# Pairwise field interactions on one core: half of the unfolded groups' products by ScalarE and GpSimd, products in two half rings, output matmuls one at a time, another order at the start

## The diff under test

- In the in groups, units 0 and 2 are copied from PSUM by ScalarE into a ring of two buffers `stage`, and multiplied there by GpSimd. VectorE keeps units 1 and 3.
- `products` (3 groups deep) and `folds` (4 deep) give way to `firsts` (6 deep, units 0 and 2) and `seconds` (3 deep, units 1 and 3); a fold is written over `firsts`.
- The first in group stands fourth in a tile rather than seventh, and in groups are summed two groups later rather than one.
- The W matmuls go one at a time after eight groups rather than in pairs after four; the first three of the last tile stand in the loop as well.
- At the start the kernel columns `k` come by SyncE's queue, two quads by ScalarE's, and TensorE waits for the selector and the bias after the first group's terms and not before them. The ring of `x` has 4 buffers and no longer 5.

```diff
-X_RING = 5
+X_RING = 4
 TERM_RING = 3
-PRODUCT_RING = 3
-FOLD_RING = 4
+FIRST_RING = 6
+SECOND_RING = 3
+STAGE_RING = 2
-PHASES = [("quad", 1), ("quad", 2), ("quad", 3), ("in", 0), ("quad", 4), ("in", 1), ...
+PHASES = [("quad", 1), ("quad", 2), ("in", 0), ("quad", 3), ("quad", 4), ("in", 1), ...
+DMA_GROUPS = ()
+POOL_UNITS = [(g, i) for g in IN_GROUP for i in (0, 2)]
-VISITS = sorted((g + (3 if GROUPS[g][0] == "quad" else 1), [g]) for g in range(G))
+VISITS = sorted((g + (3 if GROUPS[g][0] == "quad" else 2), [g]) for g in range(G))
-Y_AT = {5: [(0, 0), (0, 1)], 6: [(0, 2), (0, 3)], 8: [(1, 0), (1, 1)], 11: [(1, 2), (1, 3)]}
+Y_AT = {27: [(0, 0)], 28: [(0, 1)], 29: [(0, 2)], 34: [(0, 3)], 35: [(1, 0)], 36: [(1, 1)], 37: [(1, 2)], 38: [(1, 3)]}
+        def home(t, g, i):
+            at = G * t + g
+            return (firsts[:, at % FIRST_RING], seconds[:, at % SECOND_RING])[i % 2][:, i // 2, :]
...
         @block.sync
+            load_k(0)
+            load_x(0, 1, None)
+            load_k(1)
+            load_x(0, 2, None)
+            load_k(2)
+            load_x(0, 0, None)
+            load_in(0, 0, None)
+            load_x(0, 3, None)
+            load_k(3)
...
         @block.tensor
-                if n >= TERM_RING:
-                    pe.wait_ge(products_ready, n - TERM_RING + 1)
+                wait_slot(t, g, i)      # staged for ScalarE's units, products_ready for VectorE's
...
-            pe.wait_ge(consts_landed, 32)
             for t in range(TILES):
                 for g in range(G):
                     wait_inputs(t, g)
                     for i in range(GROUP):
                         unit_terms(t, g, i)
+                    if (t, g) == (0, 0):
+                        pe.wait_ge(consts_landed, 32)
...
+            for g in SUM_ORDER[[a for a, groups in VISITS for _ in groups].index(G):]:
+                sum_group(last, g)
+            for k in range(BANKS):
+                if k == BANKS - 1:
+                    pe.wait_ge(sums_saved, BANKS * TILES)
+                    y_part(0, k, last_y[0]).then_inc(y_ready, 1)
+                mm = y_part(1, k, last_y[1])
...
         @block.gpsimd
+                        if by_pool(g, i):
...
+                            nc.gpsimd.tensor_tensor(home(t, g, i).rearrange("p (h b) -> p h b", h=2),
+                                                    stage[:, (done - 1) % STAGE_RING].rearrange("p (h b) -> p h b", h=2),
+                                                    factor(g, i), ALU.mult).then_inc(pool_products_ready, 1)
...
+                        nc.gpsimd.tensor_tensor(first, first, second, ALU.add).then_inc(folds_ready, 1)
...
         @block.scalar
+                nc.scalar.copy(stage[:, (done - 1) % STAGE_RING], terms[n % TERM_RING].rearrange("p h b -> p (h b)")
+                               ).then_inc(staged, 1)
...
+            act.dma_start(quad_x[:, 0], x_quads[0, 0]).then_inc(quad_landed[0], 16)
+            act.dma_start(sel_sb[:], sel).then_inc(consts_landed, 16)
+            act.dma_start(quad_x[:, 1], x_quads[0, 1]).then_inc(quad_landed[1], 16)
+            act.dma_start(bias_sb[:], bias).then_inc(consts_landed, 16)
```

More of the change, by code:

```diff
@@ L24 @@
 GROUP = 4
-X_RING = 5
+X_RING = 4
 TERM_RING = 3
-PRODUCT_RING = 3
-FOLD_RING = 4
+FIRST_RING = 6
+SECOND_RING = 3
+STAGE_RING = 2
 BANK_GROUPS = 8
 BANKS = 4
-PHASES = [("quad", 1), ("quad", 2), ("quad", 3), ("in", 0), ("quad", 4), ("in", 1), ("quad", 5), ("quad", 6),
+PHASES = [("quad", 1), ("quad", 2), ("in", 0), ("quad", 3), ("quad", 4), ("in", 1), ("quad", 5), ("quad", 6),
           ("in", 2), ("quad", 7)]
@@ L50, with how_folded, by_pool, units_by @@
 IN_UNITS = list(zip(EVEN_CHUNKS, ODD_CHUNKS))
-VISITS = sorted((g + (3 if GROUPS[g][0] == "quad" else 1), [g]) for g in range(G))
-Y_AT = {5: [(0, 0), (0, 1)], 6: [(0, 2), (0, 3)], 8: [(1, 0), (1, 1)], 11: [(1, 2), (1, 3)]}
+DMA_GROUPS = ()
+POOL_UNITS = [(g, i) for g in IN_GROUP for i in (0, 2)]
+VISITS = sorted((g + (3 if GROUPS[g][0] == "quad" else 2), [g]) for g in range(G))
+Y_AT = {27: [(0, 0)], 28: [(0, 1)], 29: [(0, 2)], 34: [(0, 3)], 35: [(1, 0)], 36: [(1, 1)], 37: [(1, 2)], 38: [(1, 3)]}
+SAVES = {10: 0, 18: 1, 25: 2, 33: 3}
+Y_SAVES = {34: 0, 38: 1}
 SUM_ORDER = [g for _, groups in VISITS for g in groups]
 LAST_UNFOLDED = (29, 30)
[L60 to L65, removed]
+def how_folded(t, g):
+    if GROUPS[g][0] == "in" or t == TILES - 1 and g in LAST_UNFOLDED:
+        return None
+    return "dma" if g in DMA_GROUPS else "pool"
+def by_pool(g, i):
+    return (g, i) in POOL_UNITS
+FOLDS = {how: [(t, g) for t in range(TILES) for g in range(G) if how_folded(t, g) == how] for how in ("pool", "dma")}
 def summed(t, g):
     return G * t + SUM_ORDER.index(g) + 1
+def units_by(pool, t, g, i):
+    per = sum(by_pool(h, j) == pool for h in range(G) for j in range(GROUP))
+    return per * t + sum(by_pool(h, j) == pool for h in range(G) for j in range(GROUP) if (h, j) <= (g, i))
 def pair_index(i, j):
@@ L135, in bass_pair_interactions @@
         inner_x = sb("inner_x", [128, GROUP, 2, COLS])
-        products = sb("products", [128, PRODUCT_RING, GROUP, 2, COLS])
-        folds = sb("folds", [128, FOLD_RING, 2, 2 * COLS])
+        firsts = sb("firsts", [128, FIRST_RING, 2, 2 * COLS])
+        seconds = sb("seconds", [128, SECOND_RING, 2, 2 * COLS])
+        stage = sb("stage", [128, STAGE_RING, 2 * COLS])
         pair_sums = sb("pair_sums", [128, BANKS, COLS])
@@ L154, in bass_pair_interactions @@
         terms_ready = sem("terms_ready")
+        staged = sem("staged")
         products_ready = sem("products_ready")
+        pool_products_ready = sem("pool_products_ready")
         folds_ready = sem("folds_ready")
+        dma_folds_landed = [sem(f"dma_folds_landed{i}") for i in range(2)]
         groups_summed = sem("groups_summed")
@@ L168, in wait_x, with wait_products, wait_folded, wait_home @@
             eng.wait_ge(x_landed[x_slot(t, v)], 16 * ((QUADS * t + v) // X_RING + 1))
+        def wait_products(eng, t, g):
+            eng.wait_ge(products_ready, units_by(False, t, g, GROUP))
+            if units_by(True, t, g, GROUP):
+                eng.wait_ge(pool_products_ready, units_by(True, t, g, GROUP))
+        def wait_folded(eng, t, g):
+            if how_folded(t, g) == "pool":
+                eng.wait_ge(folds_ready, FOLDS["pool"].index((t, g)) + 1)
+            else:
+                f = FOLDS["dma"].index((t, g))
+                eng.wait_ge(dma_folds_landed[f % 2], 16 * (f // 2 + 1))
+        def home(t, g, i):
+            at = G * t + g
+            return (firsts[:, at % FIRST_RING], seconds[:, at % SECOND_RING])[i % 2][:, i // 2, :]
+        def wait_home(eng, t, g, i):
+            before = G * t + g - (FIRST_RING, SECOND_RING)[i % 2]
+            if before >= 0:
+                if i % 2 and how_folded(*divmod(before, G)):
+                    wait_folded(eng, *divmod(before, G))
+                else:
+                    eng.wait_ge(groups_summed, summed(*divmod(before, G)))
+        def factor(g, i):
+            kind, a, u = GROUPS[g]
+            return inner_x[:, i] if kind == "in" else quad_x[:, u, i % 2, :].unsqueeze(1).to_broadcast([128, 2, COLS])
+        def wait_factor(eng, t, g):
+            kind, a, u = GROUPS[g]
+            if kind == "in":
+                eng.wait_ge(in_landed, 16 * (3 * t + a + 1))
+            else:
+                eng.wait_ge(quad_landed[u], 16 * (t + 1))
         block = ctx.enter_context(nc.Block())
@@ L173, in _, with load_k, load_x @@
         def _(sp):
-            def load_x(t, v, free):
+            def load_k(phase):
+                a = GROUP * 128 * sum(PHASE_GROUPS[:phase])
+                b = a + GROUP * 128 * PHASE_GROUPS[phase]
+                sp.dma_start(k_sb[:, a:b], k[:, a:b]).then_inc(k_landed[phase], 16)
+            def load_x(t, v, after):
                 if t == TILES:
                     return
-                if free:
-                    sp.wait_ge(terms_ready, free)
+                if after is not None:
+                    sp.wait_ge(terms_ready, N * after[0] + GROUP * (after[1] + 1))
@@ L179, in load_x, with load_quad, load_in @@
                 sp.dma_start(x_sb[:, x_slot(t, v)], x[t, v]).then_inc(x_landed[x_slot(t, v)], 16)
-            def load_quad(t, u, free):
+            def load_quad(t, u, after):
                 if t == TILES:
                     return
-                if free:
-                    sp.wait_ge(products_ready, free)
+                if after is not None:
+                    wait_products(sp, *after)
                 sp.dma_start(quad_x[:, u], x_quads[t, u]).then_inc(quad_landed[u], 16)
-            def load_in(t, g, free):
+            def load_in(t, g, after):
@@ L201, in _ @@
-            for u in range(3, QUADS - 1):
-                load_quad(0, u, 0)
+            load_k(0)
[7 more added lines that the diff above has]
+            load_k(3)
+            load_quad(0, 2, None)
+            load_k(4)
```

(113 more changed lines are left out.)

## What the kernel has to compute

```python
rows, cols = np.triu_indices(32, k=1)
p = feat_emb[:, rows, :]                            # 2048 x 496 x 64
q = feat_emb[:, cols, :]
pij = jnp.einsum('bpe,dpe,bpd->bp', p, kernel, q)   # 2048 x 496
return pij @ W.T + b                                # 2048 x 256
```

## Baseline

| | before |
|---|---|
| median of 3 runs | 643.44 us |
| the profiled execution, its time | 644.43 us |
| its span in the profile | 642.1 us |
| TensorE (PE) busy | 629.1 us, 98% |
| VectorE (DVE) busy | 571.0 us, 89% |
| GpSimd (POOL) busy | 499.6 us, 78% |
| ScalarE (ACT) busy | 16.1 us, 3% |
| chain that ended last | PE 98%, DMA 1% |
| PE idle ahead of the first terms / ahead of the last y parts | 8.54 us / 0.70 us |
| first 10 us, 10 to 15 us, 15 to 20 us: moved by DMA | 206 and 379, 415, 435 GB/s |

### One profiled run, no edit

One profiled execution on the slowest core, in us unless ns is written; L12 is line 12 of the kernel. 1 busy time (PEld: TensorE's weight loads), 2 busy tenths in 40 slices (PEclk: granted clock), 3 DMA queues, 4 the chain that ended last, 5 costly groups with the idle time before them and its releaser, 6 DMA issues.

```text
span 642.1 us, 7354 instructions
## 1 busy us (share of the span) xinstructions
PE 629.1 (98%) x3152; PEld 209.3 (33%) x3152; DVE 571.0 (89%) x496; ACT 16.1 (3%) x25; POOL 499.6 (78%) x114
## 2 busy tenths in 40 slices
PE   4999999999999999999999999999999999999997
PEld 2233333333333333333333333333333333333332
DVE  2998899989986889989997789998999687999890
ACT  0000000000000000000000000000000000000001
POOL 0978599879993769978996558995999475899670
PEclk9999999999999999999999999999999999999999
DMA  8992600162105240044302342006320505000000
GB/s 339 425 400 101 230 0 1 58 237 99 66 2 213 54 192 1 0 179 149 132 2 72 141 166 80 1 1 230 131 98 1 187 27 181 1 0 2 1 0 34
DMA packets 13424, 67.94 MB, mean 106 GB/s; under 512 B 1616, under 2 KB 1744, under 8 KB 11344
## 3 DMA queue, kind: packets, MB, share of 16 engines
q1 hardware_dynamic: 10368, 56.63, 23.8%
q10 hardware_dynamic: 3024, 10.84, 4.2%
HBM read 65.37 MB, written 2.10 MB: 105 GB/s over the span
## 4 chain that ended last, share of the span: by engine, by line
PE 98%; DMA 1%; ACT 0%; ACTq 0%; issue 0%
PE terms L240 72%; PE sums L251 21%; PE y_ps L272 4%; DMA bias_sb<-in_bias 1%; PE terms L272 0%; ACT y_sb L357 0%; ACT products L357 0%; ACT pair_sums L353 0%; ACTq L362 0%; ACTq L349 0%; ACTq L359 0%; ACTq L356 0%
## 5 line engine op out<-in xcount | busy, mean ns | idle before, releaser
L342 POOL TENSOR_TENSOR folds<-products 128x2048 f32<-128x2048 f32 x110 | 499.4, 4543 | 122.9 <-DVE products L332 117.3
L332 DVE TENSOR_TENSOR products<-terms,quad_x 128x1024 f32<-128x1024 f32 x448 | 515.7, 1217 | 50.5 <-PE terms L240 49.5
L240 PE MATMUL terms<-x_sb,k_sb 64*128 64x512 f32 x1984 | 472.8, 610 | 8.7 <-DMA bias_sb<-in_bias 8.5
L240 PEld LDWEIGHTS terms<-x_sb,k_sb 64*128 64x128 f32 x1984 | 173.8, 187 | 307.1 <-issue 164.0
L251 PE MATMUL sums<-folds,sel_sb 128*32 128x512 f32 x880 | 117.0, 604 | 0.0
L332 DVE TENSOR_TENSOR products<-terms,inner_x 128x1024 f32<-128x1024 f32 x48 | 55.4, 1217 | 5.8 <-PE terms L240 5.8
L251 PEld LDWEIGHTS sums<-folds,sel_sb 128*32 128x32 f32 x880 | 17.4, 107 | 83.2 <-issue 83.2
L272 PE MATMUL y_ps<-pair_sums,wt_sb 128*128 128x512 f32 x56 | 27.8, 618 | 0.7 <-ACT pair_sums L353 0.7
L251 PE MATMUL sums<-products,sel_sb 128*32 128x512 f32 x224 | 26.4, 593 | 0.0
L353 ACT COPY pair_sums<-sums 128x512 f32<-128x512 f32 x16 | 9.4, 585 | 475.9 <-PE sums L251 475.9
L272 PEld LDWEIGHTS y_ps<-pair_sums,wt_sb 128*128 128x128 f32 x56 | 9.5, 189 | 19.2 <-issue 17.6
## 6 DMA issues: line engine op xcount, KB each, us to landing
inner_x<-in_x_in SPq DMA_DIRECT2D x12, 2048.0 KB, 8.2
x_sb<-in_x SPq DMA_DIRECT2D x32, 512.0 KB, 7.7
quad_x<-in_x_quads SPq DMA_DIRECT2D x28, 512.0 KB, 3.3
k_sb<-in_k ACTq DMA_DIRECT2D x1, 1792.0 KB, 36.3
out_y<-y_sb ACTq DMA_DIRECT2D x7, 256.0 KB, 7.6
k_sb<-in_k ACTq DMA_DIRECT2D x1, 1536.0 KB, 29.2
k_sb<-in_k ACTq DMA_DIRECT2D x1, 1280.0 KB, 24.7
k_sb<-in_k ACTq DMA_DIRECT2D x4, 256.0 KB, 16.7
```

Source lines behind the costliest of these rows:

```text
L240: mm = pe.matmul(terms[n % TERM_RING][:, h, :], k_sb[64 * h:64 * h + 64, at:at + 128], x_sb[64 * h:64 * h + 64, x_slot(t, v), pr, :], star ...
L332: nc.vector.tensor_tensor(products[:, (G * t + g) % PRODUCT_RING, i], terms[n % TERM_RING][:, :, :], xi, ALU.mult).then_inc(products_ready, 1)
L342: nc.gpsimd.tensor_tensor(folds[:, f % FOLD_RING], z[:, :, 0, :], z[:, :, 1, :], ALU.add).then_inc(folds_ready, 1)
```

## Expected

The prediction took TensorE to bound the kernel nearly everywhere, with VectorE only just hidden. Gains at the start, in the fourth group, first stretches and end, less the cost of single W matmuls, summed to about -5: 638.6 us, range 634.5 to 643.0.

## On the chip

New time over old: 1.0081, so slower.

The kernel became slower: 648.48 us (median of 4 runs, 648.28 to 649.81) against 643.36 us for the kernel before (4 runs), a ratio of 1.0081, 95% interval 1.0064 to 1.0099. That is 0.8%: little, but clear of the noise.

The account below looks back on a forecast made before the run.

Parts of the forecast that it names:

- first terms start earlier: Start: first terms, which waited for the bias until 8.54 us, come at 6.5 us, waiting only for k and x: -2.0.
- first in group, two products off VectorE: In group now fourth: two units off VectorE while VectorE still sets the pace: -2.2 us, once.
- W matmul inside the first stretch without a sum, three tiles: In three tiles a W matmul now stands inside the first stretch without a sum: -3 x 1.0 us.
- the other stretches without a sum: In groups elsewhere: TensorE was not held there, so VectorE's relief gives nothing and the stretch without a sum stays.
- W matmuls singly: Twelve to fifteen more W visits, each with about 0.19 us beyond its passes: +2.3 to +2.9 us.
- end of TensorE's work: End: the 0.7 us in which TensorE waited for the last save is filled: -0.5 us.
- its way to 648 us: GpSimd and ScalarE chain 0.5 us or more behind per in group, first groups awaiting k: near 648 us; slower 0.07.

Follow-up runs that it names:

- the four kernels of the experiments: Changed kernel with x of quad 4 loaded ahead: 643.57 us; on top, last output half not waiting 641.70, VectorE making all products 645.39, or ScalarE's table loaded early 642.82.

## Looking back

### Why the prediction was wrong

The prediction was 638.6 us, about 5 us less than before; the kernel took 648.48 against 643.36. The main cause is a load in the wrong place of a queue. With `k` moved to SyncE's queue and the ring of `x` cut to four, the `x` of quad 4 was issued at 25.9 us behind all of `k` and five quads, landed 20.3 us later, and held TensorE for 4.79 us. With the half clock that followed, the terms of two groups with no sum between them took 14.77 us where they had taken 8.11. With that one load put ahead of the later `k` and quads, which then wait with it, it landed in 3.1 us and the kernel took 643.57 us: 4.9 less than without this, and as much as the kernel before (643.51). Whether a fifth buffer for `x`, with `k` still in SyncE's queue, would have done the same was not run.

Term by term, from the two traces (the profiled executions, 642.1 and 648.0 us of span):

| what | forecast | measured |
|---|---|---|
| first terms start earlier | -2.0 us | 8.54 to 6.94: -1.6 |
| first terms to VectorE's fifth product | nothing | 7.81 to 7.22: -0.6 |
| first in group, two products off VectorE | -2.2 | 11.38 to 11.65 from VectorE's fifth product to the first sum: +0.3 |
| W matmul inside the first stretch without a sum, three tiles | -3.0 | 3 x (8.11 - 7.26): -2.6 |
| the other stretches without a sum | nothing | 8 x (8.14 - 8.11): +0.2 |
| W matmuls singly | +2.3 to +2.9 | 24 x 1.056 - 12 x 1.914: +2.4 |
| end of TensorE's work | -0.5 | its lag behind the kernel before falls from 4.81 to 4.29: -0.5 |
| wait of the last output half for a store | not seen | 2.07 - 0.42: +1.6 |
| wait for x of quad 4, with the slow clock after it | not seen | 14.77 - 8.11: +6.7 |
| sum | about -5 | +5.9, as the spans differ |

The -0.6 in the first units is no known effect of the change: with the same first units the four kernels of the experiments took from 7.1 to 7.8 us for this part.

- **What bounds the kernel** was read rightly: TensorE, at 3.63 us of terms and 1.00 us of sum for a quad group, the same numbers after the change. Taking two products off VectorE in the later in groups (the groups that are not folded) gave nothing against the kernel before, as was forecast: the stretch without a sum is 8.14 us where it was 8.11.
- **The step that failed** is the start. The prediction put the new order of loads at -2.0 us, from what came first alone, and put the `x` of quad 4, now behind a wait and behind all of `k`, at nothing without a reason. It cost 6.7 us. The prediction did name "the first groups wait for k behind x in one queue" within its way to 648 us; it was the other way round, x behind k, and one group. The number of that sentence, near 648, came out for another reason: its main part, GpSimd and the chain through ScalarE falling behind in each in group, did not happen. With the load of `x` put ahead, giving both products of each in group back to VectorE made the kernel slower by 1.8 us, not faster (645.39 against 643.57).
- It could have been worked out from the profile of the kernel before: its DMA engines move some 0.4 MB in a microsecond from 5 us on. Ahead of this load stood about 16 MB (8.1 of `k`, 3.7 of quads, 2.1 of x in four loads, 2.1 for the in group, 0.6 of W and constants). An estimate from that is 16.6 / 0.42 = 40 us, and some 2 for the slow first microseconds, and then its own half MB: 43 to 44 us, where TensorE wants it at 41.4. It landed at 46.3, so the estimate finds the wait but makes it too short.
- **The first in group** was mis-sized by 2.5 us: forecast -2.2, measured +0.3. I turned two products of VectorE, 2 x 1.1 us, into time of TensorE. From VectorE's fifth product to the first sum it took 11.38 us with VectorE making all products, in the kernel before and in the changed one alike, and 11.11 with two of them by ScalarE and GpSimd and ScalarE's table loaded early: the relief is worth 0.27 us. As built, the 1.28 us table load in front of ScalarE's first copy took 0.55 us, so the gain became a loss of 0.27. Why the relief is worth so little is my reading of the program, and was not tested apart: TensorE waits for the product made three units earlier, so a unit taken over early in a group frees a buffer only for its last unit, and after that sums set the pace.
- **The wait at the end** was in the diff: the wait for stores went from the caller into the helper, and so came to the last half, too. With that wait taken off the last half, and the load of `x` put ahead, the kernel took 641.70 us, 1.87 less than with the load put ahead alone. The prediction had this term, too, at nothing.
- The other terms held within half a microsecond.

Had the two unseen waits not been there, the change would have brought -1.8 us (641.70 against 643.51), not -5. So it forecast too much gain even without them.

### What to carry to other kernels

When a ring is cut or loads change their queue, list each load with the bytes issued ahead of it, divide by the rate that the trace shows, and compare with the moment its reader wants it; a load behind a wait belongs ahead of bulk that is needed later. A stall of TensorE can cost more than its length: here 4.79 us of waiting cost 6.66, as the clock had fallen to half. Time taken off an engine is not time off the engine that feeds it: 2.2 us less work for VectorE gave 0.27 us. Look up which buffer each unit frees, and what sets the pace by the time it is used.

### What the runs showed of the hardware

- A load of 512 KB took 3.1 us from issue to landing when the loads ahead of it had nearly all landed, and 20.3 us with 6.8 MB of later `k` and quads issued ahead of it in the same queue. The issues themselves were held up too: one of a quad's load took 4.28 us of the queue's time instead of some 0.4. The Trainium skill ("DMA: Bandwidth & Descriptors", Queues, rings and completion order) says that each DMA engine takes the descriptors of a ring in order; both times agree with that.
- In a wait of 4.79 us without work TensorE's granted clock fell to 0.50 (1.2 of 2.4 GHz) between 44 and 45 us, and it came back between 51 and 52 us, with TensorE at work since 46.3. The 16 matmuls took 6.27 us instead of 3.63.
- GpSimd's product of 128x1024 took 2.37 us and its fold of 128x2048 written over its own input 4.55 us, as long as the fold into another buffer; neither changed the 1.22 us of VectorE's product beside them.
